# Two transformer blocks on one core: the row maximum carried as one more channel of the scores, and another merged order

## The edit

A key block's zero rows get one row of ones (`unit` picks the first of the other head's 16 rows), and for each head the queries are copied with the negated row maximum added on that row (`lifted`). The second computation of the scores then gives scores minus maximum in one f32 product for each head and tile of keys. The f32 maxima are written straight into rows of a zeroed tile, one of five in a ring, and transposed in f32. ScalarE copies them out once for each head, scaled by `unit`, and GpSimd adds the queries. `split`, `nparts`, `sel` and the bf16 products are gone. The attention result before normalisation moves from `xT` to a part of `hT`. `MERGE` and `PLACES` are replaced whole (not shown).

```diff
+MAXIMA = 5
...
-        out = s[0] + [("split", b, l, c, 0)] + s[1][0:2] + [("maxT", b, l, c, 0)] + s[1][2:4] + [("split", b, l, c, 1)]
+        out = s[0] + s[1][0:2] + [("maxT", b, l, c, 0)] + s[1][2:4]
...
-        out = s[0] + [("split", b, l, c, 0)] + s[1] + [("maxT", b, l, c, 0), ("split", b, l, c, 1)]
+        out = s[0] + s[1] + [("maxT", b, l, c, 0)]
...
-        nT = [xT[s][:, 1, :].bitcast(BF16).rearrange("p (m n) -> p m n", m=KT) for s in per]
+        lifted = [(xhat[s], xT[s]) for s in per]
...
+        summed_up = [hT[s][:, 1:1 + KT, :] for s in per]
...
-        nmax = [sb(f"nmax{s}", [P, KT, QUAD, NT, 2]) for s in per]
-        nparts = [sb(f"nparts{s}", [P, KT, NT, P], BF16) for s in per]
+        nmax = [sb(f"nmax{i}", [P, NT, P]) for i in range(MAXIMA)]
...
-            def split(b, l, c, m):
...
-                for t in range(NT):
-                    last = g.tensor_copy(to[:, t, :, :, 0], frm[:, t])
-                pool_wrote.wait(pool, pool_wrote.wrote(last))
-                for t in range(NT):
-                    last = g.tensor_tensor(to[:, t, :, :, 1], frm[:, t], to[:, t, :, :, 0], ALU.subtract)
-                last.then_inc(max_split[s], 1)
+            def lift(b, l, c, m):
+
+                s, to = b % SLOTS, lifted[b % SLOTS][m][:]
+                brought(pool, ("maxT", b, l, c, m))
+                g.tensor_tensor(to, to, q[s][:, m, :].unsqueeze(1).to_broadcast([P, 2, N]), ALU.add).then_inc(max_lifted[s], 1)
...
-                    last = a.activation(k[s][:, :, h, :], k_turn[s], ACT.Copy, scale=mask[:, h:h + 1])
+                    last = a.activation(k[s][:, :, h, :], k_turn[s], ACT.Identity, scale=mask[:, h:h + 1], bias=unit[:, h:h + 1])
...
-            def max_out(b, l, c, m):
+            def max_apart_out(b, l, c, m):
+
                 s, key = b % SLOTS, ("maxT", b, l, c, m)
-                reads(a.activation(nT[s][:, m, :], one(full(act, key))[:, 0:N // 2].bitcast(BF16), ACT.Copy), key)
+                ps = one(full(act, key))
+                for h in range(2):
+                    last = a.activation(lifted[s][m][:, h, :], ps[:, 0:N], ACT.Copy, scale=unit[:, h:h + 1])
+                reads(last, key)
...
-                a.activation(xT[s][:, m, :], bank[:, 0:N], ACT.Copy, scale=mask[:, 0:1]).then_inc(halved[s], 1)
+                a.activation(summed_up[s][:, m, :], bank[:, 0:N], ACT.Copy, scale=mask[:, 0:1]).then_inc(halved[s], 1)
...
+                buf = nmax[NMAX.of[(b, l, c, m)][0]]
+                if u == 0 and NMAX.before[(b, l, c, m)] is None:
+                    dve.wait_ge(max_zeroed, 1)
+                elif u == 0:
+                    full(dve, ("maxT", *NMAX.before[(b, l, c, m)]))
+                rows = buf[:].rearrange("p t (j r) -> p j t r", r=32)[:, :, :, 0:PAIR:HD]
...
             def max_t(b, l, c, m):
                 s, key = b % SLOTS, ("maxT", b, l, c, m)
-                pe.wait_ge(max_split[s], nth(b, 8, (l * 2 + c) * 2 + m))
-                ps = one(free(pe, key))[:, 0:N // 2].bitcast(BF16)
+                brought(pe, ("s", b, l, c, m, 3 if c == SELF else 1))
+                ps = one(free(pe, key))
                 for t in range(NT):
-                    last = t_.transpose(ps[:, t * P:(t + 1) * P], nparts[s][:, m, t, :], identb[:])
+                    last = t_.transpose(ps[:, t * P:(t + 1) * P], nmax[NMAX.of[(b, l, c, m)][0]][:, t, :], ident[:])
                 fills(last, key)
 
             def weights(b, l, c, m, u):
 
                 s, key = b % SLOTS, ("p", b, l, c, m, u)
                 if u == 0:
-                    brought(pe, ("maxT", b, l, c, m))
+                    pe.wait_ge(max_lifted[s], nth(b, 8, (l * 2 + c) * 2 + m))
                 ps = two(free(pe, key))
-                if c == SELF:
-                    h, jj = u // 2, u % 2
-                    for t in range(NT):
-                        for i in range(2):
-                            j = 2 * jj + i
-                            t_.matmul(ps[:, i, t * N:(t + 1) * N], k[s][quarter(j), m, h, t * P:(t + 1) * P], q[s][quarter(j), m, :],
-                                      start=(t == 0), stop=False, tile_position=(32 * j, 0), skip_group_check=True)
+                for n in range(2):
                     for i in range(2):
-                        j = 2 * jj + i
-                        for t in range(NT):
-                            last = t_.matmul(ps[:, i, t * N:(t + 1) * N], sel[quarter(j), h, :], nT[s][quarter(j), m, :],
-                                             start=False, stop=True, tile_position=(32 * j, 0), skip_group_check=True)
-                else:
...
+                        j = 2 * (u % 2) + i
+                        h = u // 2 if c == SELF else n
+                        keys = k[s][quarter(j), m, h, n * P:(n + 1) * P] if c == SELF else kc[s][quarter(j), m, h, :]
+                        last = t_.matmul(ps[0:P if c == SELF else S, i, n * N:(n + 1) * N], keys, lifted[s][m][quarter(j), h, :],
+                                         start=True, stop=True, tile_position=(32 * j, 0))
                 fills(last, key)
```

More of the change, by code:

```diff
@@ L164 @@
 PLACES = (
-    "012001023104230423402640261020264520640460142604260262650265026024620020642452064064602605650242062141214501246016042670"
-    "470042764601245260246702401202302460246304624014252045401240320132023232320101214620261012467206450264014620642012064120"
-    "146264262642641024064064360460462462043064034632012064204646216234624602460523046364026301245206452604120640210241064062"
-    "401672306120462046023012320102610106210120123202064520640265625062056204012401401260426426410460640624024540260260262064"
-    "102462106241262462045604064014601230120264562450124602640324632012062306401621402034602306126403101240123042320124010101"
-    "012323204620406523402046046024670264020426204601246042602642462416024606064126412461643062452604234206523402024601021026"
-    "42104621460204260412364246012036412345323232320123232323232"
+    "012013201203102602460241260241026014214602642640126043640460462406340646032460360404260246023403460106450140625260523234"
+    "026701624023460246201426402342354205264014620454010420123204320120123232301201020430623042306204320642014620106241246142"
+    "064204562406204626026016204212614624623462024164206720462426416402645014602562602045064230461021321643146216402043602463"
+    "012306412604154213232304234024632010216420120462067426426016014267240461026043670430642602640124604206232604304600467012"
+    "406426742072402246014264204501264106420674570240672360426701426120312640236023452306306450146201501012320432063230120632"
+    "046704610642067601264064262406456042064602064065420430460460264026412612460462026430304630641260245042604267450264010462"
+    "40624026102460234630461230642643610245010101012301010101010"
 )
@@ L206, in __init__ @@
     def __init__(self, size):
-        self.size, self.turn, self.of = size, 0, {}
+        self.size, self.of, self.before, self.keys = size, {}, {}, []
     def give(self, key):
-        self.of[key] = (self.turn % self.size, self.turn // self.size)
-        self.turn += 1
+        turn = len(self.keys)
+        self.of[key] = (turn % self.size, turn // self.size)
+        self.before[key] = self.keys[turn - self.size] if turn >= self.size else None
+        self.keys.append(key)
 def assign(order):
-    banks, probs = Places(), Ring(2)
+    banks, probs, maxima = Places(), Ring(2), Ring(MAXIMA)
     banks.last = {6: ("bias", 0), 7: ("first_mods", 0)}
@@ L222, in assign @@
             banks.give(st, wide=True)
+            if name == "s" and st[5] == 0:
+                maxima.give(st[1:5])
             if name == "p":
@@ L230, in assign @@
             banks.give(("out", *st[1:5]), filled=False)
-    return banks, probs
+    return banks, probs, maxima
 class Steps:
@@ L249 @@
 ORDER = plan()
-BANKS, PROBS = assign(ORDER)
+BANKS, PROBS, NMAX = assign(ORDER)
 def build(nc, ins, out):
@@ L270, in build @@
         ident = sb("ident", [P, P])
-        identb = sb("identb", [P, P], BF16)
         cos = sb("cos", [P, N])
@@ L284, in build @@
         b_kc_masked = sb("b_kc_masked", [P, 2, KT])
-        pick = sb("pick", [P, 2])
-        sel = sb("sel", [P, 2, P], BF16)
+        unit = sb("unit", [P, 2])
         eighth = sb("eighth", [P, 4])
@@ L348, in build @@
         sin_done, k_roped, q_roped, k_masked = slots("sin_done"), slots("k_roped"), slots("q_roped"), slots("k_masked")
-        kc_roped, kc_masked, max_split = slots("kc_roped"), slots("kc_masked"), slots("max_split")
-        halved, normed = slots("halved"), slots("normed")
+        kc_roped, kc_masked = slots("kc_roped"), slots("kc_masked")
+        halved, normed, max_lifted = slots("halved"), slots("normed"), slots("max_lifted")
         cond_load, cols_load, rows_load, first_mods, rest_mods, w_ln_load = (
@@ L355, in build @@
             sem("pro_exp"), sem("pro_dve"), sem("bias_turned"), sem("bias_read"), sem("mods_full"), sem("gates_out"), sem("gates_ready"))
```

(114 more changed lines are left out.)

## What the kernel has to compute

```
def _attn(q, k, v):                       # both layers, self and cross
    scores = einsum('bqhd,bkhd->bhqk', q, k) * 16 ** -0.5
    w = softmax(scores, axis=-1)          # exp(s - rowmax(s)) / sum
    return einsum('bhqk,bkhd->bqhd', w, v)

x = x + gate * (attn(q, k, v) @ W_proj + b_proj)     # self, 256 keys
x = x + attn(q_c, k_c, v_c) @ W_cproj + b_cproj      # cross, 77 keys
x = x + gate * mlp(ln(x))                            # 256 -> 1024 -> 256
```

## Where the time went without the edit

| what | value |
|---|---|
| median of three runs | 914.96 us |
| the profiled execution, its own time | 915.22 us |
| its span in the trace | 913.2 us |
| granted TensorE clock, mean | 0.989 |
| DMA, mean rate over the span | 25 GB/s |
| chain that ended last | TensorE 87%, VectorE 7%, ScalarE 2% |

### Profiler output for the unedited kernel

How to read it: one execution, slowest core, us unless ns; L and a number is a source line. 1 busy time by engine, 2 the same in 40 slices (tenths; PEclk the granted TensorE clock), 3 DMA queues, 4 the chain that set the end, 5 groups by cost and what they waited for, 6 DMA issues and landing times.

```text
span 913.2 us, 17874 instructions
## 1 busy us (share of the span) xinstructions
PE 878.9 (96%) x7273; PEld 635.9 (70%) x7273; DVE 594.2 (65%) x1170; ACT 408.3 (45%) x689; POOL 174.4 (19%) x440
## 2 busy tenths in 40 slices
PE   3999999999999999999999999999999999999998
PEld 2765567678876667667787656677688755666887
DVE  4476764775577597784743596773874686899610
ACT  1314651664223545645435535545624346456521
POOL 5000111122212102121120111222322110132210
PEclk9999997999999999999999999999999999999999
DMA  9520003000000000000000000000000000000000
GB/s 318 206 94 2 2 1 100 5 5 24 24 24 24 2 2 1 6 4 24 9 24 24 13 1 6 1 11 1 2 1 1 1 1 1 2 1 3 1 24 23
DMA packets 17240, 23.22 MB, mean 25 GB/s; under 512 B 4115, under 2 KB 13312, under 8 KB 17160
## 3 DMA queue, kind: packets, MB, share of 16 engines
q1 hardware_dynamic: 15624, 21.67, 7.0%
q10 hardware_dynamic: 1536, 0.41, 0.2%
HBM read 19.95 MB, written 2.13 MB: 24 GB/s over the span
## 4 chain that ended last, share of the span: by engine, by line
PE 87%; DVE 7%; ACT 2%; issue 1%; DMA 1%; POOL 1%; ACTq 0%; DVEq 0%; POOLq 0%
PE psum L996 21%; PE psum L1155 12%; PE psum L1094 9%; PE psum L1134 9%; PE psum L1065 8%; PE psum L1144 7%; PE psum L1105 4%; PE psum L1005 3%; PE psum L1071 2%; PE psum L988 2%; PE psum L1099 2%; ACT probs L672 2%; PE psum L1029 2%; PE psum L1037 1%; DVE nmax L832 1%
## 5 line engine op out<-in xcount | busy, mean ns | idle before, releaser
L672 ACT ACTIVATE probs<-psum 128x1024 f32<-128x1024 f32 (+1 forms) x192 | 188.0, 1021 | 165.0 <-PE psum L1099 119.9
L832 DVE TENSOR_REDUCE nmax<-psum 128x4 f32<-128x1024 f32 (+1 forms) x192 | 200.4, 1075 | 54.8 <-PE psum L1065 39.0
L1094 PE MATMUL psum<-q,hT 32*128 32x256 f32 x1024 | 121.4, 399 | 1.4 <-DVE nmax L832 1.1
L996 PE MATMUL psum<-xT,w_up 128*128 128x256 f32 x512 | 117.7, 382 | 0.4 <-ACT xT L619 0.4
L1155 PE MATMUL psum<-w_down,hT 128*128 128x256 f32 x512 | 113.6, 380 | 0.0
L996 PEld LDWEIGHTS psum<-xT,w_up 128*128 128x128 f32 x512 | 95.3, 190 | 17.7 <-issue 5.7
L1155 PEld LDWEIGHTS psum<-w_down,hT 128*128 128x128 f32 x512 | 96.6, 190 | 15.3 <-issue 1.7
L1065 PE MATMUL psum<-hT,q 32*128 32x512 f32 x512 | 101.5, 632 | 0.5 <-ACT probs L672 0.2
L1094 PEld LDWEIGHTS psum<-q,hT 32*128 32x128 f32 x1024 | 82.5, 186 | 27.3 <-issue 15.3
L689 ACT ACTIVATE hT<-psum,b_up 128x256 f32<-128x256 f32 x128 | 53.7, 471 | 81.9 <-PE psum L996 81.7
L576 POOL CAST nparts<-nmax 128x8 bf16<-128x8 f32 x128 | 22.3, 210 | 303.6 <-DVE nmax L832 303.5
(11 more groups left out here) (114 smaller groups left out, 1198.0 us busy)
## 6 DMA issues: line engine op xcount, KB each, us to landing
gates<-gates_dram SPq DMA_DIRECT2D x8, 512.0 KB, 3.8
x<-in_x SPq DMA_DIRECT2D x8, 256.0 KB, 4.5
w_up<-in_w_up SPq DMA_DIRECT2D x2, 1024.0 KB, 7.8
w_down<-in_w_down SPq DMA_DIRECT2D x2, 1024.0 KB, 10.3
out<-x SPq DMA_DIRECT2D x8, 256.0 KB, 2.2
w_qkv<-in_w_qkv SPq DMA_DIRECT2D x2, 768.0 KB, 8.3
probs<-in_w_mod SPq DMA_DIRECT2D x1, 1024.0 KB
w_kvc<-in_w_kvc SPq DMA_DIRECT2D x2, 512.0 KB, 10.8
```

What stands on the lines that cost most here:

```text
L672: reads(a.activation(probs[0:rows, buf, at:at + 2, :], two(full(act, key))[0:rows], ACT.Exp, scale=SCALE), key)
L832: reads(d.tensor_reduce(to, src, AX.X, ALU.max, negate=True), key)
L996: last = t_.matmul(ps[:, m * N:(m + 1) * N], w[:, kk, at + m * P:at + (m + 1) * P], xT[s][:, kk, :], start=(kk == 0), stop=(kk == KT - 1))
L1094: t_.matmul(ps[:, i, t * N:(t + 1) * N], k[s][quarter(j), m, h, t * P:(t + 1) * P], q[s][quarter(j), m, :], start=(t == 0), stop=False, ti ...
```

## Expected

The prediction took TensorE's work to bound the kernel: 915 us, less 33 for the bf16 products, plus 7 for f32 transposes, gives 889 us, about 888 with a few waits fewer; range 872 to 906 us.

## Timing with the edit

The edit saved 7.2% of the run time.

The changed kernel takes 848.58 us (median of four, 847.73 to 849.5) against 914.75 us: a ratio of 0.9278, 95% interval 0.9262 to 0.9294, or 66 us less. The forecast was 888 us, between 872 and 906: the direction was right, the size 2.5 times too small.

What follows compares the result with a forecast made beforehand.

Steps and rivals of the forecast that it cites:

- TensorE bounds the kernel: Whole kernel: TensorE busy 878.9 us of a 913.2 us span, the 34 us left mostly the start.
- The bf16 products are worth 33 us: TensorE, 192 calls: removing the bf16 products saves 0.17 us a call, 33 us, at most 42 us.
- The f32 transposes cost 7 us: TensorE: the 128 transposes become f32 instead of bf16, giving back 4 to 9 us, say 7.
- The longer path by ScalarE and GpSimd stays covered: Transpose to first product: path grows roughly 2 us, little expected to reach TensorE, no term in the sum.
- the strongest way to the other side: Copies and addition uncovered in the new order: TensorE waits 0.8 us at each of 64 maxima, 51 us, about 940 us.
- The sum, 915 - 33 + 7: Whole kernel: 915 us less bf16 products plus f32 transposes gives 889 us, about 888 with a few waits fewer.

## Looking back

### Why the prediction was right in direction and wrong in size

The kernel fell from 914.75 to 848.58 us. **The main cause is the new merged order, not the new computation**: with the new order (and its PSUM banks) alone and the bf16 products kept, the kernel took 867.4 us, 48 of the 66 us (about 41 against the runs of the kernel before with the better clock, 908 us at a mean of 0.996 instead of 915 us at 0.989). The new computation alone, in the old order, took 932.3 us, slower than the kernel before; on top of the new order it brings the last 19 us (867.4 to 848.6 us).

Below, "streaming" counts each matmul record of the trace from its start by its columns (213 ns for 256 f32 columns), overlaps once; the rest of the time from TensorE's first instruction to its last is time in which it streams nothing. A 32-row product is one of the scores (first computation), of the weights (second) or of the bf16 ones.

- *TensorE bounds the kernel.* Right: busy for 96% of the span before and after. Of the 34 us in which it is idle, put down mostly to the start, 17.7 us fall into the first 50 us.
- *The bf16 products are worth 33 us.* Right in size as TensorE's work: without them the 32-row products stream for 35 us less in the old order (256.3 to 220.9 us), and the whole new computation takes 38 us from them in the new order (231.5 to 193.7 us). The forecast put it down to their own time; in a pair of neighbouring calls the products also kept the second call from starting beside the first (medians of 15 pairs: 1.83 us with them, 1.28 us without, for 0.43 us of streaming; 1.09 us where nothing else was waited for).
- *The f32 transposes cost 7 us.* Right: all products of full width stream for 6.9 us more (520.7 to 527.6 us).
- *The longer path by ScalarE and GpSimd stays covered, "the merged order has slack of whole stages there".* Wrong for the order that the forecast had before it. With the new computation in the old order, the time in which TensorE streams nothing rose from 119.5 to 164.1 us. Its idle time rose by 33 us: 9.1 us are waits for the new addition on GpSimd itself, 10.6 us two waits for VectorE, which waited for GpSimd while that worked on such additions. Up to 12 us more are the clock: it was at 1.2 GHz for 44 us in all, against 20.5 us before, and seven of those eight stretches began within 3.5 us of the start of a wait of TensorE. Additions that aren't covered were named as the strongest way to the other side, at about 940 us, for the new order; in the old order they came true, at 932.3 us. In the new order only 11.3 us of it are left (96.8 to 108.1 us). So the computation, forecast at 26 us, is worth 19 us there.
- *The sum, 915 - 33 + 7, had no term for the new order.* This is the step that failed. It took TensorE's work for fixed but for the products taken away and the transposes. But the 32-row products, scores and weights above all, kept only two of the four row groups at work for 150.1 of their 256.3 us. A call uses two row groups, one half of the array, and the new order leaves fewer calls without a partner on the other half: of the stretches of scores and weights calls that no other product interrupts, 26 of 152 consisted of a single call in the old order and 4 of 147 do in the new. Counted from the two orders, the longer half of every stretch, each product at its streaming time, sums to 209.8 us in the old order and 192.8 us in the new with the old computation, 17 of the 24.8 us measured.

That calls on different halves save time is shown by the changed kernel with nothing but the halves of some calls exchanged, so that 135 instead of 215 of 237 neighbouring calls are on different ones: 876.6 us instead of 848.6, with 220.4 us of 32-row streaming, as much as the new computation has in the old order (220.0 us). How much of the order's gain comes this way is counted, not tried: the 17 us above. With the row maximum taken over half the keys, which frees banks 0.53 us sooner, the old order gave up only 5.2 us of its 256.3 us.

The other half of what the order is worth is time in which TensorE streams nothing: 22.7 us with the old computation, 56.0 us with the new (164.1 to 108.1 us). Of the 22.7 us about 5 are the clock and 9 idle time (34 to 26 us); of the 56.0 us up to 17 are the clock and 33 idle time (67 to 34 us). It wasn't taken apart further. Which part of the order's gain is the sequence of stages and which the PSUM banks given to them was not tried either, nor an order made of the old one with only the lone calls paired.

The profile that lay before the forecast showed that being busy isn't being full, in the timeline of TensorE (start, length in us; PEld is its weight load):

```profile
317.79 3.58 PE L1065 MATMUL psum<-hT,q 32*128 32x512 f32 x16 [0.20 <-ACT probs L672]
318.79 0.30 PEld L1065 LDWEIGHTS psum<-hT,q 32*128 32x128 f32 x4 [0.70 <-DVE nmax L832]
...
320.24 0.30 PEld L1065 LDWEIGHTS psum<-hT,q 32*128 32x128 f32 x4 [0.29 <-DVE nmax L832]
...
323.16 1.14 PE L1065 MATMUL psum<-hT,q 32*128 32x512 f32 x8
```

Sixteen scores instructions, four calls, took 224 ns each in one place; eight, a pair of calls on the two halves, took 143 ns each in another. TensorE counts as busy in both. In the first place the calls ran one behind another, two of them held up until VectorE had read the maxima out of their banks: partners on other halves that stand next to each other don't always run side by side.

The Trainium skill, page "TensorE: Matmul & The Clock Gate", section "The mechanism", says that tiles on different row groups run at once in the array; the traces agree, by 1.08 us for two calls on different halves and 1.92 us for the same two calls on one half. The Trainium skill, page "Perfetto Trace Analysis", section "Tensor Engine Instruction (MATMUL, LD_WEIGHTS)", says that a matmul's end in the profile is estimated from its size and not observed; here consecutive full-width instructions of 256 columns have a mean length of 380 ns and start 216 ns apart, which is why streaming is counted from the starts.

### What to carry to other kernels

Where products use only a part of the array, a busy share of 96% is no floor: count for how long each row group works, and look for calls that run alone. A change that arrives with another order of the work is two changes; give the order a term and a wide range of its own, or expect the sum to be wrong by more than the change itself. A computation that saves time on the bounding engine but lengthens a path may need its own order: here it cost 17 us in the old one and saved 19 us in the new. And a wait can cost more than its length, if the clock falls with it: look at the granted clock beside every time that is compared.

### What the runs showed of the hardware

- Products on different row groups start out of the order of the program. In the changed kernel at 275.37 us, the weights instructions (L1092), issued behind all four scores instructions (L1063), start at 275.38, while the last two scores instructions start at 275.90.
- Two calls of 32-row products on the two halves of the array took 1.08 to 1.09 us where nothing else was waited for, one call alone 1.07 us (median of twelve), two on the same half 1.92 us.
- Four short bf16 instructions behind each of two neighbouring f32 calls cost the pair 0.74 us in the place shown and 0.55 us by the medians of 15 pairs; 0.43 us of it is their own streaming in pairs. Their order among themselves made no difference (915.26 us both).
- Full-width f32 instructions of 256 columns started 216 ns apart at a granted clock of 1 (2.4 GHz) and 427 ns apart at half of it (1.2 GHz). With the new computation in the old order seven of eight stretches at 1.2 GHz, each of 3.4 or 6.8 us, began 1.1 to 3.5 us after TensorE had begun to wait, for 0.9 to 5.6 us; after other waits of that length the clock stayed.
